# The row of maxima sent from ScalarE's queue, norm statistics by a merging operation, and a new order of stages

### Which function is being tuned?

```python
def attention(xq, xkv, mask, bias):              # 16 heads of 16 channels
    q, k, v = xq @ Wq + bq, xkv @ Wk + bk, xkv @ Wv + bv
    s = einsum('bhqd,bhkd->bhqk', q, k) * scale + bias
    a = softmax(where(mask, s, -inf))
    return einsum('bhqk,bhkd->bqhd', a, v) @ Wo + bo

def norm(x, g, b):
    mu = x.mean(-1); v = ((x - mu) ** 2).mean(-1)
    return (x - mu) / sqrt(v + 1e-5) * g + b

def layer(x, ctx):                               # layers 0 and 1
    x = norm(x + attention(x, x, ...))
    x = norm(x + attention(x, ctx, ...))
    return norm(x + gelu(x @ W1 + b1) @ W2 + b2)
# layer 2: norm, attention to the normed context, a SiLU block; layer 3: attention, norm
```

### What was edited?

The DMA of the row of maxima is issued by ScalarE, right behind the copy that makes the row, and no more by SyncE. The mean and variance of a row come from one merging operation for each of the two row tiles of a half, in place of six operations on the half, and one addition remains. All fourteen strings of the order are new; two are shown in part. VectorE waits, before it writes the rest of a projection, for GpSimd to have read the rest of the loop before.

```diff
@@ -222,36 +222,36 @@
 
 
 MERGE = {
-    "first": "011101111011012100111011101111101101001111011001011101101111101101001110100122222222222202022202"
-           "2022202002222022002022202202220202",
...
-    "01": "011011101110110011112012111012111101101001112122131212332211121002102101011010110100111001200002"
...
+    "first": "022001111101111010011111011111111111110110010111110111011001101110110100122222222222022220222202"
+           "2002220222000002222022220220020000",
...
+    "01": "111100111101120111110111121111211101111212111221212230011012210110011121101121222220003302220220"
...
 }
@@ -343,7 +343,9 @@
         x_next = [hid[:, s * KT:(s + 1) * KT] for s in range(SLOTS)]
         rec = sb("rec", [P, TT, GRP])
         st6 = sb("st6", [P, TT, 6])
-        sm1 = sb("sm1", [P, 8, TT])
+        moments = sb("moments", [P, TT, 2])
+        spread_of = sb("spread_of", [P, TT])
+        rstd = sb("rstd", [P, TT])
 
         st = stack.enter_context(nc.psum_tensor("st", [P, 2, 2, TOK], F32))
         pv = stack.enter_context(nc.psum_tensor("pv", [P, TOK], F32))
@@ -496,11 +498,6 @@
                                 sp.dma_start(packed[m][g:MAXROW:MAXROW // HD, at],
                                              in_dram[m][b % SLOTS, HML.index(w), half * P:(half + 1) * P]
                                              .rearrange("(h c) n -> c h n", c=HD)).then_inc(packed_in[half], 16)
-                elif kind == "max_rows":
-                    a, g = stage[2:]
-                    sp.wait_ge(*st_drained.past(("row", b, a, g)))
-                    sp.dma_start(packed["q"][MAXROW:MAXROW + 1, g * GRP:(g + 1) * GRP], max_rows[:, g % 2]) \
-                        .then_inc(max_row_in[g], 16)
                 elif kind == "weights":
                     f = stage[2]
                     if f < 2 or b + 1 < B:
@@ -770,6 +767,9 @@
                     act.wait_ge(*st_filled.past(("row", b, a, g)))
                     act.activation(max_rows[:, g % 2], held["row", b, a, g][0:GRP, 0], ACT.Identity) \
                         .then_inc(*st_drained.mark(("row", b, a, g)))
+                    act.wait_ge(*st_drained.past(("row", b, a, g)))
+                    act.dma_start(packed["q"][MAXROW:MAXROW + 1, g * GRP:(g + 1) * GRP], max_rows[:, g % 2]) \
+                        .then_inc(max_row_in[g], 16)
                 elif kind == "scores":
                     a, n, e = stage[2:]
                     k_kind, k = ATT_KIND[a], n % TT
@@ -857,6 +857,8 @@
                 s = b % SLOTS
                 if kind == "project":
                     a, m = stage[2:]
+                    if LOOP_NO[b, a]:
+                        dve.wait_ge(*pool_step.past(("l", *before(b, a), m)))
                     for t in range(KT):
                         dve.wait_ge(*act_step.past(("h", b, a, m, t)))
                         dve.scalar_tensor_tensor(rest[m][:, t], held["proj", b, a, m, t], bias(m, a, t), high[m][s][:, t],
@@ -899,21 +901,16 @@
                     for i in (2 * half, 2 * half + 1):
                         ins = dve.bn_stats(st6[:, i, :], y[:, i, :])
                     chain(ins, ("stats", b, tag, half))
-                    e, odd, me, mo = st6[:, at, 1], st6[:, at, 4], st6[:, at, 2], st6[:, at, 5]
-                    dve.tensor_tensor(sm1[:, 0, at], e, odd, ALU.add)
-                    dve.tensor_tensor(sm1[:, 1, at], me, mo, ALU.add)
-                    chain(dve.tensor_tensor(sm1[:, 2, at], e, odd, ALU.subtract), ("halves", b, tag, half))
-                    dve.tensor_scalar(sm1[:, 3, at], sm1[:, 0, at], 0.5, None, ALU.mult)
-                    chain(dve.tensor_tensor(sm1[:, 4, at], sm1[:, 2, at], sm1[:, 2, at], ALU.mult), ("sq", b, tag, half))
-                    chain(dve.scalar_tensor_tensor(sm1[:, 5, at], sm1[:, 4, at], float(D // 4), sm1[:, 1, at],
-                                                   ALU.mult, ALU.add), ("var", b, tag, half))
-                    dve.tensor_scalar(sm1[:, 6, at], sm1[:, 5, at], 1.0 / D, EPS, ALU.mult, ALU.add) \
+                    for i in (2 * half, 2 * half + 1):
+                        ins = dve.bn_aggr(moments[:, i, :], st6[:, i, :])
+                    chain(ins, ("moments", b, tag, half))
+                    dve.tensor_scalar(spread_of[:, at], moments[:, at, 1], EPS, None, ALU.add) \
                         .then_inc(*row_step.mark(("eps", b, tag, half)))
                 elif kind == "scale":
                     tag, half = stage[2:]
                     dve.wait_ge(*pool_step.past(("rstd", b, tag, half)))
                     for i in (2 * half, 2 * half + 1):
-                        ins = dve.tensor_scalar(y[:, i, :], y[:, i, :], sm1[:, 3, i:i + 1], sm1[:, 7, i:i + 1],
+                        ins = dve.tensor_scalar(y[:, i, :], y[:, i, :], moments[:, i, 0:1], rstd[:, i:i + 1],
                                                 ALU.subtract, ALU.mult)
                     ins.then_inc(*row_step.mark(("scale", b, tag, half)))
 
@@ -955,7 +952,7 @@
                     tag, half = stage[2:]
                     at = slice(2 * half, 2 * half + 2)
                     pool.wait_ge(*row_step.past(("eps", b, tag, half)))
-                    pool.tensor_tensor(sm1[:, 7, at], sm1[:, 6, at], m_half[:, at], ALU.pow) \
+                    pool.tensor_tensor(rstd[:, at], spread_of[:, at], m_half[:, at], ALU.pow) \
                         .then_inc(*pool_step.mark(("rstd", b, tag, half)))
                 elif kind == "out":
                     half = stage[3]
```

More of the change, by code:

```diff
@@ L224 @@
 MERGE = {
-    "first": "011101111011012100111011101111101101001111011001011101101111101101001110100122222222222202022202"
-           "2022202002222022002022202202220202",
-    "01": "011011101110110011112012111012111101101001112122131212332211121002102101011010110100111001200002"
-           "22222200220022202020002022200222222222222222222",
-    "10": "000211011001121211010211110101101101011011010011010101012112222232133212101001011010101101001012"
-           "001010012222222022020222022002200202202202002020002222202202222",
@@ L231 @@
[L231 to L254, removed]
+    "first": "022001111101111010011111011111111111110110010111110111011001101110110100122222222222022220222202"
+           "2002220222000002222022220220020000",
+    "01": "111100111101120111110111121111211101111212111221212230011012210110011121101121222220003302220220"
+           "22020022022020020222020202002222020202202020200",
@@ new lines @@
+    "10": "010110212110121102121122122213210112300110101011101011101010010011110100101011010101121101011021"
+           "222223222022022020220022020222020202200022220202220202200000000",
+    "11": "011011020111211021001111210121222022001110011101002211112101122220012002122222002011201010110101"
+           "00110101011002110012222222022222202022202222022002220202020002222202220202200",
+    "20": "010021121012111012121122202021121002111120111011011112111211111011001220020221212220011200210101"
+           "1000110000200022122222222222202220202200222022022220200222220222022002",
@@ new lines @@
+    "21": "030011212111211301121111011212220220112100211110011011101100001111121101101011011011011212222232"
+           "2202020022022022202020022202022000222202202202202000000",
+    "30": "011011020111211021001111212112222232011011123001010101110100110011110100101011010101121101011021"
+           "222223222022022020220022020222020202200022220202220202200000000",
+    "31": "011011020111211021001111210121222022001110011101002211112303101122113111010101010101103322033333"
+           "212100222022202323011202222322200221100210222222220202022202202202002202202022000222202020222202"
+           "0",
@@ new lines @@
+    "40": "010110201121110211000212122202200110221111230331000011033223131112331111032032222130121322221101"
+           "210210110221021022220110020121112110210222222220200202202202022022020220022020000022220202022220"
+           "20",
+    "41": "010110201103221110130021211111221201210110111211121111212111110101012121101211001021211023120000"
+           "2232020222220202202202002220202202200202000222220020222002020000000000",
+    "50": "011011020111211021001111210121110210111021211012101112111131021112111211101212301012210002002022"
+           "220222233022220220202202200220202202200202000222220020222002020000000000",
@@ new lines @@
+    "51": "011011020111211021001111212112222230101011101010111010100110021121101001010110101011010100110100"
+           "1333332303333303303333033303330333303000000333330330330330000030",
+    "00": "111100111101120111110111101110111211112113101101011100111011101100110121323333322223332330300030"
+           "333303033300320233330033000333330333303300230000",
+    "last": "011011020111211021001111210120102110101101101011001101010000111101010110101010011010101100212100"
+           "00000000022220000000200",
```

### What did one profiled run look like?

The page is one execution under the profiler, slowest core; times in us unless marked ns, Lnnn a source line. Parts: engine busy times, 40 slices in busy tenths (PEclk is TensorE's granted clock), DMA queues, the critical chain, the costliest instruction groups (busy, mean ns, idle before and its releaser), DMA issues.

```text
span 4038.5 us, 61075 instructions
## 1 busy us (share of the span) xinstructions
PE 3822.6 (95%) x22860; PEld 2101.7 (52%) x23156; DVE 2467.9 (61%) x5623; ACT 2118.9 (52%) x2727; POOL 1142.7 (28%) x1051
## 2 busy tenths in 40 slices
PE   5999999999989999999989999999998999999998
PEld 3645645555555554555455455544545456555453
DVE  2575576655666477665566547666565755766556
ACT  0465465555545456555644555555554554554555
POOL 2422232222432232222242223222224322322223
PEclk8999999999999999999999999999999999999999
DMA  5211221122221131121222122112132212112111
GB/s 203 89 61 48 78 86 48 58 63 87 70 81 48 48 116 48 48 69 53 87 91 67 43 78 84 48 48 73 57 96 86 75 51 81 61 45 68 48 47 51
DMA packets 259270, 281.29 MB, mean 70 GB/s; under 512 B 24978, under 2 KB 251154, under 8 KB 255378
## 3 DMA queue, kind: packets, MB, share of 16 engines
q1 hardware_dynamic: 258980, 277.37, 21.3%
HBM read 196.79 MB, written 79.69 MB: 68 GB/s over the span
## 4 chain that ended last, share of the span: by engine, by line
PE 85%; DVE 7%; ACT 3%; SPq 2%; issue 1%; DMA 1%; POOL 1%; another core or an unknown queue 0%; DVEq 0%; POOLq 0%; ACTq 0%
PE pv L673 14%; PE st L648 13%; PE mx L722 12%; PE mx L613 12%; PE mx L590 8%; PE st L700 8%; DVE row_max L870 4%; PE mx L725 4%; PE st L599 4%; PE st L738 2%; PE mx L682 2%; ACT probs L785 2%; SPq L496 2%; PE st L627 1%; PE st L689 1%
## 5 line engine op out<-in xcount | busy, mean ns | idle before, releaser
L870 DVE TENSOR_REDUCE row_max<-mx 128x1 bf16<-128x512 f32 (+4 forms) x3072 | 1706.1, 597 | 748.5 <-PE mx L613 388.9
L785 ACT ACTIVATE probs<-st 128x1024 f32<-128x1024 f32 (+1 forms) x1344 | 1261.3, 977 | 738.5 <-PE st L648 463.7
L946 POOL TENSOR_TENSOR qm<-q_high,own_rows 128x512 bf16<-128x512 bf16 x768 | 792.6, 1041 | 1847.6 <-PE mx L613 949.0
L613 PE MATMUL mx<-k_high,qm 128*128 128x512 bf16 (+4 forms) x2776 | 849.3, 345 | 52.1 <-DVE row_max L870 44.5
L648 PE MATMUL st<-q_packed,k_packed 97*128 97x512 bf16 (+2 forms) x3072 | 825.2, 348 | 57.2 <-DMA q_packed<-max_rows 24.6
L673 PE MATMUL pv<-probs,va 128*32 128x512 f32 (+2 forms) x6144 | 707.5, 533 | 7.5 <-ACT probs L785 2.2
L613 PEld LDWEIGHTS mx<-k_high,qm 128*128 128x128 bf16 x3072 | 290.5, 98 | 615.3 <-DVE row_max L870 280.7
L648 PEld LDWEIGHTS st<-q_packed,k_packed 97*128 97x128 bf16 (+1 forms) x3072 | 286.7, 99 | 353.1 <-issue 73.0
L891 DVE TENSOR_TENSOR y<-mx,row 128x256 f32<-128x256 f32 x288 | 121.9, 424 | 430.5 <-PE mx L725 430.3
L722 PE MATMUL mx<-w2s,hid 128*128 128x256 f32 x1536 | 348.4, 380 | 0.4
L700 PE MATMUL st<-xT,w1s 128*128 128x512 f32 x768 | 344.2, 592 | 0.4
(11 more groups left out here) (93 smaller groups left out, 3672.3 us busy)
## 6 DMA issues: line engine op xcount, KB each, us to landing
k_packed<-k_parts_dram SPq DMA_DIRECT2D x576, 128.0 KB, 2.7
q_packed<-q_parts_dram SPq DMA_DIRECT2D x576, 128.0 KB, 2.7
q_parts_dram<-q_low SPq DMA_DIRECT2D x96, 256.0 KB, 2.1
k_parts_dram<-k_low SPq DMA_DIRECT2D x96, 256.0 KB, 2.1
w1s<-w_dram SPq DMA_DIRECT2D x12, 1024.0 KB, 5.1
w2s<-w_dram SPq DMA_DIRECT2D x12, 1024.0 KB, 7.2
q_parts_dram<-q_high SPq DMA_DIRECT2D x48, 256.0 KB, 2.1
k_parts_dram<-k_high SPq DMA_DIRECT2D x48, 256.0 KB, 2.1
```

The lines of the kernel that those rows point to most:

```text
L613: mm = pe.matmul(bank[:, 0:k1 - k0], qm[:, h % RING, i * P:(i + 1) * P], high["k"][s][:, t, k0:k1], start=True, stop=(k_kind == FULL))
L785: act.activation(dst[:, :, 0:w], held["scores", b, a, n, e][:, :, 0:w], ACT.Exp, scale=ATT_SCALE[a]) \
L870: dve.tensor_reduce(row_max[s][:, i, h:h + 1], held["max", b, a, h, i][:, 0:k1 - k0], AX_X, ALU.max, negate=True).then_inc(*mx_drained.mar ...
L946: pool.tensor_tensor(qm[:, h % RING], high["q"][s][:, h // HT], own_rows[:, h % HT:h % HT + 1].to_broadcast([P, TOK]), ALU.mult) \
```

### How long did it take before?

| what | value |
| --- | --- |
| median of three runs (lowest, highest) | 4043.79 us (4033.54, 4052.99) |
| the profiled execution, its span | 4040.29 us, 4038.5 us |
| TensorE busy | 3822.6 us (95%) |
| VectorE busy | 2467.9 us (61%) |
| ScalarE busy | 2118.9 us (52%) |
| GpSimd busy | 1142.7 us (28%) |
| TensorE's granted clock, mean | 0.986 |
| TensorE busy from 1100 to 1200 us, from 1300 to 1400 us | 84.33 us, 98.52 us |
| first wait of TensorE for the weights | 37.1 us, once |
| the seven small VectorE operations of the statistics (L903 to L910), 144 of each | 178.8 us |
| VectorE's statistics of a row (L900), 288 of them | 107.7 us |

### What was expected?

TensorE was taken to bound the kernel, busy 3,822.6 of 4,038.5 us. The sum was 4,043.8 - 20 (row waits) + 6 (ScalarE issuing) - 30 (maxima waits), about 4,000 us, range 3,945 to 4,045 us.

### Faster or slower?

Run time went down by 3.5%.

The kernel takes 3904.94 us (median of four runs, 3904.22 to 3907.5) where the kernel before takes 4047.56 us (four runs, 4033.54 to 4052.99): a ratio of 0.9654, 95% interval 0.9628 to 0.968. It is 3.5% faster, 143 us; the prediction was 4,000 us and no less than 3,945.

A forecast was written before the change was run, and what follows sets the result against it.

The forecast's parts named there:

- Step 1: TensorE, whole kernel: no matmul is taken away, so gains can come only from its 215.9 us of idle time.
- Step 2: TensorE's waits for VectorE's maxima: cheaper statistics and the new order together remove 30 of 59.9 us.
- Step 3: Scores' waits for the row of maxima behind SyncE's loads: ScalarE's own DMA removes 20 of 24.6 us, costing 6.
- The feared cost of 192 issues on ScalarE: ScalarE's queue: up to 121 us of issuing, nearly all in idle time, charged as 6 us.
- The rival for the slower side: Exponentials held up by order and ScalarE issuing: TensorE waits 40 us for PSUM pairs, about 4,070 us; slower, chance 0.13.

### Why was the prediction wrong?

The kernel gained 143 us where 44 were forecast. **The main cause is the new order of stages.** With the old queue and the old statistics the new order took 3920.9 us against 4048.6, 128 of the 143 us; with the new order in the eight loops of the window attention alone the kernel took 3944.8 us against 4041.5, 97 us. The merging operation adds 15.5 us (3920.4 with the old statistics in the new order, 3904.9 with the merge), and the queue nothing (3905.5 with SyncE). The direction of the forecast was right; three steps of its sum were not.

**Step 1, that the change "can only win from the 215.9 us in which TensorE stands idle", failed.** The sum has no term for the clock. 38.5 of the 132.8 us between the two profiled spans are busy time. Before, the granted clock fell from 2.4 to 1.2 GHz 18 times, besides the stretches at the start and at the end that the kernel after has too; 14 of the 18 are in the eight loops of the window attention. After, it fell not once in between. Four windows of the kernel before show two of these places (stretch, length, busy us of TensorE, weight loads, VectorE, ScalarE, GpSimd, granted clock, DMA share, GB/s):

```profile
1121.90:1127.10 5.20, 0.24 (x2) 0.01 (x1) 4.26 (x13) 0.68 (x1) 3.32 (x4) 0.68 0.00 0
1127.10:1129.30 2.20, 2.16 (x14) 1.82 (x14) 1.00 (x4) 0.28 (x1) 2.12 (x2) 0.50 0.00 0
```

```profile
1136.00:1141.00 5.00, 0.35 (x6) 0.17 (x4) 0.78 (x3) 0.39 (x1) 1.04 (x1) 0.99 0.57 172
1141.00:1144.00 3.00, 3.00 (x24) 2.21 (x23) 0.68 (x2) 1.21 (x2) 0.00 (x0) 0.50 0.00 0
```

TensorE stands still in the first row of each pair and works at half clock in the second. What that costs is read from two neighbouring matmuls in its timeline (start us, us, instruction), first at full clock, then the same kinds at half:

```profile
1131.00 0.25 PE L653 MATMUL st<-tab 128*128 128x192 bf16 x1
1131.09 0.25 PE L648 MATMUL st<-q_packed,k_packed 106*128 106x192 bf16 x1
...
1140.98 0.37 PE L653 MATMUL st<-tab 128*128 128x192 bf16 x1
1141.14 0.37 PE L648 MATMUL st<-q_packed,k_packed 106*128 106x192 bf16 x1
```

The starts are 0.09 us apart at full clock and 0.16 us at half. Over the whole span the mean clock rose from 0.986 to 0.997: some 113 us at half clock before ((1 - 0.986) x 4038.5 / 0.5), of which 23 us are left (0.003 x 3905.7 / 0.5). In some 90 us at half clock at most 45 us can be lost; 38.5 us came back. Summed over the stretches of the two traces themselves, half clock lasts 112 and 26 us, and TensorE was busy for 87.4 and 13.0 us of it; the 74.4 us of work between, done at half speed, are a loss of some 37 us. With the new order in the window loops alone the mean clock was 0.997 too and TensorE's busy time 3785.7 us, where it was 3822.6 us before: nearly all of the clock's part lies there. The Trainium skill ("TensorE: Matmul & The Clock Gate", section "What's actually happening") says that the throttled clock is the default and that activity releases it; the rows above agree: the matmuls at 1131.00 us, 1.7 us behind the first stretch at half clock, ran at full clock again. A wait on TensorE was therefore dearer than its length: 5.0 us of waiting were followed by matmuls at half clock.

**Step 2, that the order and the statistics together take 30 of the 59.9 us of waits for maxima, was the term of the wrong size.** Waits for maxima fell by 43.9 us (59.9 to 16.0), the wait for the row by 24.6, and all idle time by 94.3 us: small waits for loads, for transposed rows and for projections went as well (the largest from 8.1 to 0.2 us). With the order alone changed, idle time fell to 132.9 us (3920.2 less 3787.3). The trace before showed what the order had to cure, in the timeline of VectorE and GpSimd at one of the three places of this kind, with the wait of TensorE behind them:

```profile
1121.66 0.74 DVE L900 BATCH_NORM_STATS2 st<-y 128x6 f32<-128x256 f32 x2
...
1123.23 0.17 DVE L910 TENSOR_SCALAR sm<-sm 128x2 f32<-128x2 f32 x1
1124.20 2.68 DVE L916 TENSOR_SCALAR y<-y,sm 128x256 f32<-128x256 f32 x2 [0.81 <-POOL sm L958]
1126.81 1.23 DVE L870 TENSOR_REDUCE row_max<-mx 128x1 bf16<-128x128 f32 x4
```

```profile
1124.13 1.26 POOL L965 TENSOR_TENSOR y<-y,row 128x512 f32<-128x512 f32 x1
1125.47 1.26 POOL L967 TENSOR_TENSOR y<-y,row 128x512 f32<-128x512 f32 x1
```

```profile
1127.14 0.34 PE L613 MATMUL mx<-k_high,qm 128*128 128x192 bf16 x1 [5.00 <-DVE row_max L870]
```

VectorE walks the list in order: statistics, the wait for GpSimd's root, the scaling, and only then the next maxima, for which TensorE's three banks were waiting. The scaling's two instructions take 0.41 us each as a rule, and 1.34 and 1.42 us here, while GpSimd runs its own operations on `y`. The seven small operations are about 1 us of the 5.0: the statistics were a smaller part of this wait than the place of the scaling. The Trainium skill ("SBUF — State Buffer", section "SBUF: two separate sides") states that GpSimd and VectorE's two-port modes share a port pair under an exclusive lock: whichever starts first has it for the whole instruction, and the other blocks. The scaling's end at 1126.88, just behind GpSimd's at 1126.73, agrees, and so do all 288 scalings of the trace before: the 31 that took over 0.6 us all ran beside an operation of GpSimd, and no other overlaps one by more than 0.12 us. In which mode the scaling ran, no run here shows. After, the same norm is walked like this:

```profile
1072.60 0.74 DVE L902 BATCH_NORM_STATS2 st<-y 128x6 f32<-128x256 f32 x2
...
1073.73 0.82 DVE L872 TENSOR_REDUCE row_max<-mx 128x1 bf16<-128x128 f32 x3
...
1079.61 2.46 DVE L913 TENSOR_SCALAR y<-y,moments,rstd 128x256 f32<-128x256 f32 x2
1081.99 1.40 DVE L872 TENSOR_REDUCE row_max<-mx 128x1 bf16<-128x192 f32 x5
```

The scaling is as slow as before, 2.46 us for the two, but maxima stand between the statistics and it, and TensorE has other work meanwhile: its longest wait for maxima in the whole kernel is 1.0 us. That this place in the order is what cured the wait is read from the two traces; no run moved these stages alone.

**Step 3, that issuing the row from ScalarE removes 20 us and costs 6, named the right wait, but the 20 us do not add to what the order gains.** Before, SyncE first waited for the norm to store the output, then issued the twelve loads and then the row:

```profile
1129.59 0.38 SPq L514 DMA_DIRECT2D out_dram<-y  x1
1130.02 2.19 SPq L496 DMA_DIRECT2D k_packed<-k_parts_dram  x3
...
1138.12 0.60 SPq L496 DMA_DIRECT2D q_packed<-q_parts_dram  x1
1138.77 0.65 SPq L502 DMA_DIRECT2D q_packed<-max_rows  x1
```

The row's copy was made from 1132.56 to 1133.13; its DMA was issued at 1138.77, 5.6 us later. With only the queue changed the kernel took 4021.4 us against 4041.5: the 20 us are there in the old order, and they are idle time: the mean clock stayed at 0.987. In the new order they are gone without it: 3905.5 us with SyncE's queue, 3904.9 with ScalarE's, and SyncE's queue leaves a wait of 0.7 us, once. The feared cost of 192 issues on ScalarE is nowhere: TensorE waits 15 us for exponentials in the new order whichever engine issues (15.7 us with SyncE).

**The three parts do not add up.** The queue and the merge gave 53 us together under the old order, the order 128 alone, all three 143: 53 + 128 - 143, some 38 us, can be had from either. The order also gives some time back: cut at the first exponential of each loop, the four loops of the second attention of the first sequence of each pair went from 271.3 to 276.8 us together, those of the third from 365.1 to 371.6 us and those of the fourth from 268.6 to 274.6 us.

**The rival for the slower side**, exponentials held up by issues on ScalarE, did not come; the wait for exponentials grew by 12.8 us only, and by the order.

What stays open is how much of the remaining strings' gain, about 24 us (3944.8 to 3920.9, measured beside different runs of the kernel before), belongs to which string, since they were not tried one by one. The loop lengths in the trace of the new order alone point to the second sequence of each pair, whose four loops of the fourth attention are 20.8 us shorter together, and to the fifth attention of the first, 15.1 us.

### What carries over to other kernels?

When TensorE is 95% busy, look for the few stretches where it is not, and read the granted clock of the stretch behind each: here a wait of some us on TensorE cost its length and then slow matmuls. In a list of stages walked in order by all engines, do not let an engine that frees TensorE's banks stand in a chain of small operations with a wait in it: put the work that TensorE is waiting for between the links. Try the order first and alone; a queue or an operation made cheaper may cure the same wait and be worth nothing afterwards, as the queue was here.

### What did the runs show of the hardware that was not expected?

The clock falls without any long wait too. Before, TensorE was busy 2.15 of 4.5 us with no single wait over 1.4 us, and the 3.2 us behind that ran at half clock:

```profile
1184.00:1188.50 4.50, 2.15 (x9) 0.70 (x10) 3.70 (x7) 0.59 (x1) 1.09 (x2) 1.00 0.49 164
1188.70:1191.90 3.20, 3.20 (x7) 0.84 (x7) 3.20 (x6) 0.04 (x1) 1.70 (x2) 0.50 0.47 149
```

Nor is it the same from round to round. In the kernel before, the four loops of the fourth attention of the second sequence of each pair have 4.7 to 5.3 us of idle time each; the clock fell in two of them and not in the other two, and in the kernel with the new window loops, whose strings for these loops are the old ones, in none. What decides it, no run here shows.

A scaling on VectorE with float32 from and to SBUF, 0.41 us as a rule, takes up to 2.3 us (2205 ns before, 2335 ns after, the longest of its 288) where GpSimd runs at the same time; 31 of the 288 were slowed so before and 32 after. The merging operation takes 165 ns for one row tile, about as long as one of the additions on two elements (153 and 244 ns), so that 288 merges and one addition for each half take 62.4 us in place of 178.8.
